# Four PSUM banks in turns for the MLP's down projection

**Trace summary.** The page is one execution under the profiler, slowest core; times in us unless marked ns, Lnnn a source line. Parts: engine busy times, 40 slices in busy tenths (PEclk is TensorE's granted clock), DMA queues, the critical chain, the costliest instruction groups (busy, mean ns, idle before and its releaser), DMA issues.

```text
span 2505.8 us, 40711 instructions
## 1 busy us (share of the span) xinstructions
PE 2388.6 (95%) x14896; PEld 2048.3 (82%) x14896; DVE 1241.6 (50%) x2038; ACT 864.4 (34%) x2484; POOL 809.2 (32%) x584
## 2 busy tenths in 40 slices
PE   6898999999999999999978989999999999998999
PEld 5677888888888888878766778888888888887787
DVE  6985333334433333465579853333354333334654
ACT  5964222223322222332259642222233222223311
POOL 4964222233322223210059542323243222323100
PEclk9999999999999999999989999999999999999999
DMA  5002001011011111011140020111111010110110
GB/s 200 10 10 80 34 33 59 33 54 60 35 34 34 41 40 52 13 43 59 68 165 10 10 80 34 42 50 42 50 55 35 34 42 33 47 45 14 59 42 34
DMA packets 34545, 120.16 MB, mean 48 GB/s; under 512 B 3456, under 2 KB 3712, under 8 KB 33408
## 3 DMA queue, kind: packets, MB, share of 16 engines
q1 hardware_dynamic: 34432, 118.69, 13.4%
HBM read 114.48 MB, written 4.19 MB: 47 GB/s over the span
## 4 chain that ended last, share of the span: by engine, by line
PE 83%; DVE 7%; issue 4%; ACT 4%; POOL 1%; DMA 0%; DVEq 0%; SPq 0%; ACTq 0%; POOLq 0%
PE PS L504 70%; PE PS L691 5%; PE PS L707 4%; PE PS L699 2%; DVE XN L1203 1%; PE PS L572 1%; DVE MX L1208 1%; ACT PS L1008 1%; ACT AT L1008 1%; DVE X L1227 1%; PE PS L682 1%; ACT XN L949 1%; POOL XN L367 0%; DVE SUM L1213 0%; DVE HF L1203 0%
## 5 line engine op out<-in xcount | busy, mean ns | idle before, releaser
L504 PE MATMUL PS<-AT,W 128*128 128x512 f32 x2496 | 608.4, 394 | 10.4 <-DVE AT L1295 10.4
L504 PEld LDWEIGHTS PS<-AT,W 128*128 128x128 f32 x2496 | 469.9, 190 | 116.3 <-DVE AT L1295 17.4
L429 POOL TENSOR_TENSOR PR<-PR,RC 128x512 f32<-128x512 f32 x128 | 133.4, 1042 | 979.5 <-DVE RC L1372 979.5
L1227 DVE TENSOR_TENSOR X<-PS,X 128x512 f32<-128x512 f32 x416 | 286.4, 690 | 307.0 <-PE PS L504 300.5
L504 PE MATMUL PS<-CT,W 128*128 128x512 f32 x1584 | 398.7, 401 | 29.9 <-DVE W L334 25.2
L504 PE MATMUL PS<-W,CT 128*128 128x256 f32 (+1 forms) x3264 | 406.8, 284 | 0.0
L504 PE MATMUL PS<-W,CX 128*128 128x512 f32 x1632 | 397.3, 397 | 7.4 <-DVE Q L1195 2.7
L504 PEld LDWEIGHTS PS<-W,CT 128*128 128x128 f32 x3264 | 394.7, 191 | 1.6 <-issue 0.8
L504 PEld LDWEIGHTS PS<-CT,W 128*128 128x128 f32 x1584 | 291.2, 190 | 87.8 <-DVE W L334 25.6
L504 PEld LDWEIGHTS PS<-W,CX 128*128 128x128 f32 x1632 | 299.9, 188 | 74.8 <-DVE X L1227 4.4
L1039 ACT ACTIVATE CX<-PS,VEC 128x512 fp32r<-128x512 f32 x128 | 88.3, 689 | 670.1 <-PE PS L707 670.1
(11 more groups left out here) (109 smaller groups left out, 2451.5 us busy)
## 6 DMA issues: line engine op xcount, KB each, us to landing
RAW<-in_wq SPq DMA_DIRECT2D x44, 512.0 KB, 4.4
RAW<-in_wo SPq DMA_DIRECT2D x44, 512.0 KB, 3.2
RAW<-in_wk SPq DMA_DIRECT2D x40, 512.0 KB, 3.2
RAW<-in_wv SPq DMA_DIRECT2D x40, 512.0 KB, 3.7
X<-in_x SPq DMA_DIRECT2D x2, 2048.0 KB, 9.0
BVR<-in_bv_rows SPq DMA_DIRECT2D x8, 512.0 KB, 3.7
out<-X SPq DMA_DIRECT2D x4, 1024.0 KB, 4.2
BIASVR<-in_biasv_rows SPq DMA_DIRECT2D x6, 512.0 KB, 4.9
```

The costliest lines, as they stand in the source:

```text
L429: nc.gpsimd.tensor_tensor(PR[:, :, 0:P], PR[:, :, 0:P], RC[:, 0, 0:BT].unsqueeze(2).to_broadcast([P, BT, P]), ALU.mult).then_inc(norm_done, 1)
L504: ins = nc.tensor.matmul(out, lhs(c, a), rhs(c, b), start=(k == 0), stop=(k == total - 1))
L1227: V_.tensor_tensor(X[:, tile, :], PS[:, bank, :], X[:, tile, :], ALU.add).then_inc(done, 1)
```

**Timings so far.**

- time, median of 3: 2507.77 us (2506.81 to 2510.39)
- profiled execution, its own time: 2507.58 us
- its span: 2505.8 us
- TensorE matmul busy: 2388.6 us, 95%
- TensorE weight load busy: 2048.3 us, 82%
- VectorE busy: 1241.6 us, 50%
- ScalarE busy: 864.4 us, 34%
- matmuls of the down projection (`PS<-W,HB`): 768, 189.9 us busy
- MLP stretches, from and to: about 1081 to 1255 us and 2334 to 2500 us

**Task.**

```python
h = _layer_norm(x, ln_mlp_scale, ln_mlp_offset)
h = jax.nn.gelu(h @ w_fc1 + b_fc1, approximate=False) @ w_fc2 + b_fc2
return x + h
```

**Change tried.** The down projection's product of tile t goes to bank `BC + t`, four banks in place of two; the first two blocks of a half keep `BC + t % 2`. Outside of the first blocks, a tile's matmuls wait until the same tile of the block before has been added. In the third block (m = 2 of the first call group) the tiles 0 and 1 wait as before, and the tiles 2 and 3 have no such wait. `BC` to `BC + 3` are the banks 2 to 5. VectorE's adds read the same banks.

```diff
+        def down_bank(m, t, first):
+
+            return BC + (t % 2 if first and m < 2 else t)
...
                         if first and m == 0 and t < 2:
                             pe.wait_ge(xadd, x_end + (t - 1))
-                        elif m or t:
+                        elif first and (m < 2 or m == 2 and t < 2):
                             pe.wait_ge(madd, m0 * BT + (m * BT + t - 1))
-                        else:
-                            pe.wait_ge(madd, m0 * BT - 1)
-                        triple(PS[:, BC + t % 2, :], lambda f, a: HB[:, m % 2, f, a, t * P:(t + 1) * P],
+                        elif not first:
+                            pe.wait_ge(madd, m0 * BT + (m * BT + t - 3))
+                        triple(PS[:, down_bank(m, t, first), :], lambda f, a: HB[:, m % 2, f, a, t * P:(t + 1) * P],
                                lambda f, b: w[:, b, f, :], 2).then_inc(m_ps, 1)
...
-                        add_rows(BC + t % 2, m // 2 * BT + t, m_ps, m0 * BT + (m * BT + t + 1), madd)
+                        add_rows(down_bank(m, t, first), m // 2 * BT + t, m_ps, m0 * BT + (m * BT + t + 1), madd)
```

**Predicted.** The prediction took TensorE to bound both MLP stretches. Removing the waits saves 2 x 13 x 0.29 = 7.5 us from 2507.8 us, giving 2500.3 us, 8 times in 10 between 2498.0 and 2505.5 us.

**Effect.** The kernel needs nearly the same time, 0.34% less.

The changed kernel took 2499.67 us (median of 7, 2498.77 to 2501.31), the kernel before 2507.35 us in the same runs (median of 7, 2506.12 to 2510.97). The ratio is 0.9966, with an interval of 0.9955 to 0.9978: 7.7 us, or 0.3%, are gone.

The account below looks back on a forecast made before the run.

Parts of the forecast that it names:

- The size: Both MLP stretches: a down block takes 0.29 us more than a hidden block; 2 x 13 blocks save 7.5 us.
- The wait and not the banks: Down blocks: the excess is the third tile's wait for the first tile's add, 13 waits in a stretch, 0.41 us each.
- VectorE's lateness: Down blocks: VectorE's adds still come late, but nothing on TensorE waits for them until a block later; no size.
- The age of the add now waited for: Down blocks with four banks: each tile waits for the same tile's add one block earlier, some 9 us old.
- The other side: Down blocks, following faster, each wait 0.5 us for the weight split, giving 2513 us; held unlikely, chance of slower 0.04.
- The hand-on to the second half: Second half starts earlier by the first half's share, since its loads and stores hang on the MLP's adds; no size.

**Why the prediction was right.**

The cause of the gain is a wait that is gone from 26 down-projection blocks. With two PSUM banks (the buffers that TensorE's products go to) in turns, a block's third tile waited until VectorE had added the first tile, and VectorE came to that add only after it had split the hidden values of the next block. The wait held the weight loads for 0.41 us on the mean and made a block 0.29 us longer. With four banks no block from the third of a half on waits for an add of its own, and the two MLP stretches, from the third block of a half to its last matmul, are 3.81 and 3.79 us shorter: 152.48 us each in place of 156.29 and 156.27 us, 7.60 us of the measured 7.68 us.

- *The size.* The prediction compared a hidden block of the MLP (5.44 us from start to start) with a down-projection block (5.73 us), both of 24 equal matmuls, and took the excess of 0.29 us times 26 blocks, 7.5 us, as the gain, for a time of 2500.3 us. Measured were 2499.67 us and a down block of 5.44 us. The pace of a neighbouring block of the same shape was the right floor: all 24 of the block's matmuls reached it once the wait was gone.
- *The wait and not the banks.* The prediction put the excess down to the third tile's wait. With four banks but the old waits the kernel took 2507.96 us (ratio to before 1.0006), and its down blocks 5.77 us. With the two old banks and the first tile's add moved ahead of VectorE's last splitting instruction, the down blocks went at 5.44 us and the MLP stretches took 152.48 us each, the length that four banks give. The whole time of that kernel fell by 2.9 us only at the median, as 6 of its 10 executions, against 5 of 20 before, were some 5 us longer at a lower granted clock; shorter executions against shorter ones it gained 7.1 us, longer against longer 6.9 us. In the MLP the two ways are equal.
- *VectorE's lateness.* The prediction said that the adds would stay late and that nothing would wait for them until a block later. In the changed kernel they start 2.20 us after the block's first matmul, as before, and an additional VectorE instruction, which made them 0.47 us later still, left the changed kernel at 2498.74 us. The same instruction in the kernel of before stretched each of the 26 blocks by 0.47 us and the two MLP stretches by 12.3 us.
- *The age of the add now waited for.* The prediction had each tile wait for the same tile's add of the block before, some 9 us old. It is somewhat less: a first tile's add ends at about 2363.8 us (the pair starts at 2363.05 and lasts 1.42 us) and that tile's next matmuls start at 2371.73 us, 8 us later. With a lateness of a few tenths of a us at stake this changes nothing.
- *The other side.* The prediction's way to a slower kernel was that blocks which follow faster have to wait for VectorE's split of the weight slab. In the changed kernel a split ends at 2368.32 us (2367.10 plus 1.22), and the next down block's weight loads start at 2371.51 us: 3.2 us in hand, and no wait in the trace.
- *The hand-on to the second half.* The prediction had the second half start earlier by the first half's share. In the profiled executions TensorE starts the second half 8.9 us after the first half's last matmul before (1255.08 to 1263.98) and 8.4 us after it now (1248.52 to 1256.88), so the first half's gain is passed on whole.

The busy share of TensorE hides such a loss. Over the first of these MLP stretches the matmul rows of the kernel before cover 156.12 of 156.29 us, 99.9%, and yet 3.81 us could be had. The Trainium skill, "Perfetto Trace Analysis", section "Identifying the Most-Contended Engine", says that matmul busy time is no good measure of how near a kernel is to its limit, since matmuls are pipelined. As the Trainium skill has it there, the share of the peak operations that the kernel reaches and the weight loads' busy share are read in its place. On the matmul rows the trace agrees, by the 99.9%. The weight loads' share was lower and rose: 124.94 of 156.29 us before and 125.94 of 152.48 us after, 79.9% and 82.6%. How much could be had came from neither share, but from the blocks' times from start to start.

**What to carry to other kernels.**

Where two kinds of blocks issue the same number of equal matmuls, compare their start-to-start times; the difference, times the number of blocks, is an estimate of what a wait costs if the wait rows show one there, also where the matmul rows show almost no idle time. Here it gave 7.5 us, and 7.6 us came; the wait rows alone, 10.6 us, would have been too much. A buffer rotation that ties the producer to a consumer in the same block makes it pay for whatever the consumer's engine does first: lengthen the rotation until the wait reaches back a block, or move the consumer's instruction ahead of work that isn't urgent. Here four banks, and with two banks an add put earlier, both took the MLP stretch from 156.3 to 152.48 us. To see whether the wait or the buffers as such make the difference, change one without the other; and delay the consumer by a known amount in both kernels, and measure the delay that it really got.

**What the runs showed of the hardware.**

Within the first down block of an MLP, before its last two tiles, TensorE has a gap of 3.11 us, in which it waits for VectorE. The granted clock stood at 1.00 until then. The 36 matmuls after it took 10.10 us in the changed kernel and 8.61 us in the kernel with four banks and the old wait. The granted clock by stretch after that gap, in the changed kernel:

```profile
1086.10:1089.35 3.25, 3.25 (x10) 2.55 (x11) 2.44 (x4) 1.05 (x2) 0.00 (x0) 0.72 0.00 0
1089.35:1092.85 3.50, 3.50 (x13) 2.82 (x12) 2.40 (x4) 0.00 (x0) 0.00 (x0) 0.77 0.00 0
1092.85:1096.04 3.19, 3.19 (x15) 2.63 (x14) 1.47 (x3) 0.00 (x0) 0.00 (x0) 1.00 0.02 5
```

And in the kernel with four banks and the old wait:

```profile
1086.54:1089.80 3.26, 3.26 (x14) 2.73 (x15) 2.63 (x5) 1.04 (x2) 0.00 (x0) 1.00 0.00 0
1089.80:1092.00 2.20, 2.20 (x11) 1.70 (x10) 2.20 (x4) 0.00 (x0) 0.00 (x0) 1.00 0.00 0
```

After a gap of the same length TensorE's granted clock fell in the one and stayed at 1.00, its level of 2.4 GHz, in the other. In the changed kernel it was still 1.00 for about 1.4 us after the matmuls had begun again, then 0.50, the level of 1.2 GHz, from about 1087.5 to 1090.3 us, and 1.00 from 1091.0 us on; the means of 0.72 and 0.77 above are mixtures of the two. It cost 1.5 us in that half (10.10 against 8.61 us), against the change's gain of 3.8 us. It isn't the change's doing: the kernel before took 10.20 and 10.09 us for these matmuls in its two halves. In five of the six profiled executions these matmuls took 10.08 to 10.26 us in both halves, in the sixth 8.61 and 8.65 us; what decides it isn't known. The MLP stretches above are counted from behind it.
